# Product keys: each head's softmax total taken as the accumulated output of its selection, reciprocals and diagonals made by pairs of heads

**Profiler page.** How to read it: one execution, slowest core, us unless ns; L and a number is a source line. 1 busy time by engine, 2 the same in 40 slices (tenths; PEclk the granted TensorE clock), 3 DMA queues, 4 the chain that set the end, 5 groups by cost and what they waited for, 6 DMA issues and landing times. The chain is left out here.

```text
span 2074.2 us, 45383 instructions
## 1 busy us (share of the span) xinstructions
PE 1798.6 (87%) x13820; PEld 1321.4 (64%) x13820; DVE 1283.9 (62%) x2907; ACT 1041.9 (50%) x2161; POOL 690.5 (33%) x648
## 2 busy tenths in 40 slices
PE   5679899788999997998999999899769879999654
PEld 3557655688888884886787588588645533333554
DVE  5633467528898876664665666566478767775432
ACT  4133346236666656554654655555327426666222
POOL 2000011027777753452352254235111031110065
PEclk9879989889999998999999999999879969999767
DMA  2300000000000000000000000000030000000022
GB/s 74 137 1 0 0 1 0 1 1 1 1 1 1 1 1 1 2 1 3 2 1 2 2 2 1 2 2 1 1 111 1 1 1 1 1 1 1 1 60 60
DMA packets 18809, 25.10 MB, mean 12 GB/s; under 512 B 2043, under 2 KB 15807, under 8 KB 17855
## 3 DMA queue, kind: packets, MB, share of 16 engines
q1 hardware_dynamic: 17599, 20.66, 2.9%
q0 software_dynamic: 1024, 2.10, 0.4%
HBM read 17.64 MB, written 5.11 MB: 11 GB/s over the span
## 5 line engine op out<-in xcount | busy, mean ns | idle before, releaser
L1961 DVE TENSOR_REDUCE l2x_neg_max<-ps 128x1 f32<-128x589 f32 x256 | 195.7, 766 | 169.2 <-PE ps L1771 166.7
L1350 POOL TENSOR_TENSOR l1f_sums<-l1f_sim 128x2048 f32<-128x2048 f32 x64 | 238.3, 3735 | 104.7 <-DVE l1f_chosen L1499 88.9
L1383 PE MATMUL ps<-l1f_diagonal,l1f_chosen 128*128 128x128 f32 x2048 | 239.5, 277 | 24.6 <-DVE l1f_chosen L1499 15.3
L1383 PEld LDWEIGHTS ps<-l1f_diagonal,l1f_chosen 128*128 128x128 f32 x2048 | 234.5, 193 | 35.5 <-DVE l1f_chosen L1499 18.1
L1799 PE MATMUL ps<-ident,product_keys 128*128 128x128 f32 (+1 forms) x1280 | 200.6, 280 | 6.0 <-DVE l2x_probsT L1967 3.6
L1911 ACT COPY l2x_probsT<-ps 128x256 f32<-128x256 f32 x256 | 95.7, 374 | 217.4 <-PE ps L1799 216.3
L1903 ACT ACTIVATE product_keys<-ps,l2x_neg_max 128x589 f32<-128x589 f32 x256 | 194.4, 759 | 7.4 <-DVE l2x_neg_max L1961 4.1
L1696 POOL TENSOR_TENSOR l2x_q_low<-early_experts,l2x_q_high 64x512 fp32r<-64x512 f32 x128 | 162.6, 1270 | 91.9 <-ACT l2x_q_high L1877 66.7
L2525 DVE TENSOR_REDUCE l3f_neg_max<-ps 128x2 f32<-128x1024 f32 x128 | 153.8, 1223 | 62.6 <-PE ps L2410 59.1
L1499 DVE SCALAR_TENSOR_TENSOR l1f_chosen<-l1f_sums,l1f_top,ps 128x1024 f32<-128x1024 f32 x128 | 157.5, 1272 | 33.5 <-ACT ps L1447 32.7
L1816 PE MATMUL ps<-l2x_probsT,product_keys 128*64 128x128 f32 (+1 forms) x2560 | 168.2, 277 | 6.3 <-ACT l2x_probsT L1911 3.4
(11 more groups left out here) (435 smaller groups left out, 3428.3 us busy)
## 6 DMA issues: line engine op xcount, KB each, us to landing
early_experts<-in_l0f_w SPq DMA_DIRECT2D x2, 1024.0 KB
early_experts<-in_l3f_w SPq DMA_DIRECT2D x1, 2048.0 KB, 7.6
product_keys<-in_l3f_w SPq DMA_DIRECT2D x1, 2048.0 KB, 12.7
sorted_rows<-zeros SPq DMA_DIRECT2D x1, 1472.0 KB, 16.6
l3m_rows<-sorted_rows SPq DMA_DIRECT2D x4, 320.0 KB, 4.3
product_keys<-in_l1f_wq SPq DMA_DIRECT2D x1, 1024.0 KB, 7.6
product_keys<-in_l1f_wqT SPq DMA_DIRECT2D x1, 1024.0 KB, 9.1
sorted_y<-l3m_y SPq DMA_DIRECT2D x2, 512.0 KB, 3.2
```

Source lines behind the costliest of these rows:

```text
L1350: nc.gpsimd.tensor_tensor(sums[:, n % SUM_SLOTS].rearrange("p h (i j) -> p h i j", i=K), sim[:, t % 2, h:h + 2, :].unsqueeze(3).broadcast_ ...
L1383: ins = nc.tensor.matmul(TURNED[:, c * P:(c + 1) * P], chosen[:, n % CHOSEN_SLOTS, h % 2, c * P:(c + 1) * P], diagonal[:, t % 2, h, :], st ...
L1961: nc.vector.tensor_reduce(neg_max[:, u % 2:u % 2 + 1], S(u), AX.X, ALU.max, negate=True).then_inc(maxed, 1)
```

**Old kernel.**

| | us |
|---|---|
| time, median of 3 (2082.04 to 2083.95) | 2083.19 |
| the profiled execution: its time, its span | 2076.07, 2074.2 |
| busy in the whole span: TensorE, VectorE, ScalarE, GpSimd | 1798.6, 1283.9, 1041.9, 690.5 |
| 648 to 668 us, within the changed loop: the same engines, of 20 us | 19.27, 17.63, 12.65, 14.90 |
| from one tile's last pair on TensorE to the next tile's (601.13 to 620.34) | 19.21 |
| granted TensorE clock, 488 to 768 us | 1.00 |

**Task.**

```python
def _L1_ffn_ref(x, w_q, bn_gamma, bn_beta, keys, down_embed, up_embed):
    H, KD, TOPK, NUM_KEYS = 8, 128, 8, 32
    q = jnp.einsum('bnd,de->bne', x, w_q)
    q = (q - mean) * jax.lax.rsqrt(var + BN_EPS) * bn_gamma + bn_beta
    q = q.reshape(b, n, 2, H, KD).transpose(2, 0, 1, 3, 4)
    sim = jnp.einsum('pbnhd,hkpd->pbnhk', q, keys)
    sx, ix = jax.lax.top_k(sim[0], TOPK)
    sy, iy = jax.lax.top_k(sim[1], TOPK)
    all_scores = (sx[..., :, None] + sy[..., None, :]).reshape(b, n, H, TOPK * TOPK)
    all_indices = (ix[..., :, None] * NUM_KEYS + iy[..., None, :]).reshape(b, n, H, TOPK * TOPK)
    scores, pk = jax.lax.top_k(all_scores, TOPK)
    indices = jnp.take_along_axis(all_indices, pk, axis=-1)
    wd, wu = down_embed[indices], up_embed[indices]
    h = gelu_new(jnp.einsum('bnd,bnhkd->bnhk', x, wd))
    h = jax.nn.softmax(scores, axis=-1) * h
    return jnp.einsum('bnhk,bnhkd->bnd', h, wu)
```

**Patch.** The total of a head's softmax is now the accumulated output of the instruction that selects (`accum_out` of the 1024 kept exponentials). The subtraction, the small exponential and the reduction over the top eight fall away. The reciprocal is taken behind each pair of heads, once the selection of the pair has been written, and ScalarE writes the two diagonals of a pair behind the first exponentials of the following pair; those of a tile's last pair come behind the first exponentials of the next tile, ahead of `take_scores`. TensorE waits for the diagonals pair by pair.

```diff
--- before.py
+++ after.py
@@ -1315,17 +1315,16 @@
         fold_keys(k, sim_weights, sim_shift)
         sim, ranked = sb("sim", [P, 2, 2 * H, K]), sb("ranked", [P, 2 * H, TOP])
         pair_sums, top = sb("pair_sums", [P, H, TOP * TOP]), sb("top", [P, 2, H, TOP])
-        neg_max, top_exp = sb("neg_max", [P, 2, H]), sb("top_exp", [P, H, TOP])
-        total, inv_total = sb("total", [P, H]), sb("inv_total", [P, 2, H])
+        neg_max, total, inv_total = sb("neg_max", [P, 2, H]), sb("total", [P, 2, H]), sb("inv_total", [P, 2, H])
         diagonal = sb("diagonal", [P, 2, H, P])
         sums, chosen = sb("sums", [P, SUM_SLOTS, 2, E]), sb("chosen", [P, CHOSEN_SLOTS, 2, E])
         mixed = sb("mixed", [P, E])
         homes = (k.places["early_experts"][:], k.XN[:].rearrange("p t d -> p (t d)"), k.places["product_keys"][:], sb("active", [P, 6 * E])[:])
         active = [home[:, at * E:(at + 1) * E] for home in homes for at in range(home.shape[1] // E)]
         assert len(active) == T
-        (own, multiplied, sim_ready, shifted, top_ready, inv_ready, diag_ready, sums_ready, exp_ready, chosen_ready, turned,
+        (own, multiplied, sim_ready, top_ready, inv_ready, diag_ready, sums_ready, exp_ready, chosen_ready, turned,
          h_ready, active_ready, mixed_ready, out_ready, added, negated) = [k.sem("l1f_" + n) for n in (
-            "own", "multiplied", "sim_ready", "shifted", "top_ready", "inv_ready", "diag_ready", "sums_ready", "exp_ready",
+            "own", "multiplied", "sim_ready", "top_ready", "inv_ready", "diag_ready", "sums_ready", "exp_ready",
             "chosen_ready", "turned", "h_ready", "active_ready", "mixed_ready", "out_ready", "added", "negated")]
 
 
@@ -1371,8 +1370,8 @@
 
                 def turn_weights(t, p):
                     n = t * PAIRS + p
+                    pe.wait_ge(diag_ready, n + 1)
                     if p == 0:
-                        pe.wait_ge(diag_ready, t + 1)
                         if t >= 1:
                             pe.wait_ge(mixed_ready, t)
                         else:
@@ -1416,19 +1415,18 @@
                     act.wait_ge(multiplied, t + 1)
                     if t >= 2:
                         act.wait_ge(sums_ready, (t - 1) * PAIRS)
-                        act.wait_ge(shifted, t - 1)
+                        act.wait_ge(top_ready, t - 1)
                     nc.scalar.copy(sim[:, t % 2].rearrange("p g k -> p (g k)"), ps[:, SIM, :]).then_inc(sim_ready, 1)
 
-                def top_exponentials(t):
-                    act.wait_ge(shifted, t + 1)
-                    nc.scalar.activation(top_exp[:], top_exp[:], ACT.Exp).then_inc(top_ready, 1)
+                def negate(t):
+                    act.wait_ge(top_ready, t + 1)
                     nc.scalar.activation(neg_max[:, t % 2, :], top[:, t % 2, :, 0], ACT.Copy, scale=-1.0).then_inc(negated, 1)
 
-                def diagonals(t):
-                    act.wait_ge(inv_ready, t + 1)
-                    if t >= 2:
+                def diagonals(t, p):
+                    act.wait_ge(inv_ready, t * PAIRS + p + 1)
+                    if p == 0 and t >= 2:
                         act.wait_ge(turned, (t - 1) * PAIRS)
-                    for h in range(H):
+                    for h in (2 * p, 2 * p + 1):
                         ins = nc.scalar.activation(diagonal[:, t % 2, h, :], k.ident[:], ACT.Copy, scale=inv_total[:, t % 2, h:h + 1])
                     ins.then_inc(diag_ready, 1)
 
@@ -1452,17 +1450,20 @@
                     activate(t)
                     if t == 1:
                         take_scores(1)
-                top_exponentials(0)
+                negate(0)
                 act.wait_ge(active_ready, T)
                 for t in range(T):
                     exponentials(t, 0)
-                    diagonals(t)
+                    if t >= 1:
+                        diagonals(t - 1, PAIRS - 1)
                     if 1 <= t < T - 1:
                         take_scores(t + 1)
                     for p in range(1, PAIRS):
                         exponentials(t, p)
+                        diagonals(t, p - 1)
                     if t + 1 < T:
-                        top_exponentials(t + 1)
+                        negate(t + 1)
+                diagonals(T - 1, PAIRS - 1)
 
             @block.vector
             def _(dve):
@@ -1478,16 +1479,12 @@
                     chain(nc.vector.tensor_tensor(pair_sums[:].rearrange("p h (a b) -> p h a b", a=TOP),
                                                   ranked[:, 0:H, :].unsqueeze(3).broadcast_to([P, H, TOP, TOP]),
                                                   ranked[:, H:2 * H, :].unsqueeze(2).broadcast_to([P, H, TOP, TOP]), ALU.add))
+                    if t >= 2:
+                        dve.wait_ge(negated, t - 1)
                     for h in range(H):
                         ins = nc.vector.max(top[:, t % 2, h, :], pair_sums[:, h, :])
-                    chain(ins)
-                    nc.vector.tensor_tensor(top_exp[:], top[:, t % 2], top[:, t % 2, :, 0].unsqueeze(2).broadcast_to([P, H, TOP]),
-                                            ALU.subtract).then_inc(shifted, 1)
-
-                def invert(t):
+                    ins.then_inc(top_ready, 1)
                     dve.wait_ge(top_ready, t + 1)
-                    chain(nc.vector.tensor_reduce(total[:], top_exp[:], AX.X, ALU.add))
-                    nc.vector.reciprocal(inv_total[:, t % 2], total[:]).then_inc(inv_ready, 1)
 
                 def choose(t, p):
                     q = t * PAIRS + p
@@ -1498,7 +1495,11 @@
                         dve.wait_ge(exp_ready, n + 1)
                         nc.vector.scalar_tensor_tensor(out=chosen[:, q % CHOSEN_SLOTS, h % 2, :], in0=sums[:, q % SUM_SLOTS, h % 2, :],
                                                        scalar=top[:, t % 2, h, TOP - 1:TOP], in1=exponential_banks(n), op0=ALU.is_ge,
-                                                       op1=ALU.mult).then_inc(chosen_ready, 1)
+                                                       op1=ALU.mult, accum_out=total[:, t % 2, h:h + 1]).then_inc(chosen_ready, 1)
+                    if t >= 2:
+                        dve.wait_ge(diag_ready, q - 2 * PAIRS + 1)
+                    dve.wait_ge(chosen_ready, 2 * q + 2)
+                    nc.vector.reciprocal(inv_total[:, t % 2, 2 * p:2 * p + 2], total[:, t % 2, 2 * p:2 * p + 2]).then_inc(inv_ready, 1)
 
                 def mix(t):
                     dve.wait_ge(turned, (t + 1) * PAIRS)
@@ -1514,7 +1515,6 @@
 
                 rank_keys(0)
                 rank(0)
-                invert(0)
                 for t in range(T):
                     choose(t, 0)
                     if t >= 1:
@@ -1526,8 +1526,6 @@
                     if t + 1 < T:
                         rank(t + 1)
                     choose(t, 3)
-                    if t + 1 < T:
-                        invert(t + 1)
                     if t % NT == 0 and t > 0:
                         add(t // NT - 1)
                 mix(T - 1)
```

**After the run.** Slower: a run takes 3.2% more time than it did.

The changed kernel took 2146.2 us (median of four, 2140.48 to 2152.69), beside 2082.61 us for the kernel before on the same chip: a ratio of 1.0318 (95% interval 1.0283 to 1.0354), 63.6 us more. The profiled execution took 2140.48 us, its span 2138.7 us, where the kernel before had 2076.07 and 2074.2.

A forecast was written before the change was run, and what follows sets the result against it. The prediction took TensorE to bound the loop and summed 2083 - 17 (saved idle time) + 49 (gap before the first pair) + 28 (held-up addition) + 6 (start and accumulation) = 2149 us, range 2112 to 2175.

The forecast's parts named there:

- The saving of 1.15 us a tile: TensorE's idle time before the last pair goes with VectorE's subtraction: 1.15 us a tile, 17 us over 15 tiles.
- The 6 us set aside for the start and the accumulated output: Allowance of about 6 us added to the forecast time for the kernel's start and for accumulation.
- The gap of 3.5 us behind the similarity product: TensorE idles 3.5 us in each of 14 tiles until ScalarE writes the first pair's diagonals: +49 us.
- The hold-up of the addition: GpSimd starts first and holds VectorE's addition of the key pairs up by about 3.5 us: +28 us over 15 tiles.
- the wait ahead of the last pair: Last selection, next exponentials and diagonals come about 1.9 us after TensorE wants them: +28 us over 15 tiles.
- the sum: Whole forecast for the changed kernel: 2083 - 17 + 49 + 28 + 6 = 2149 us.
- the step "if the gaps lower the clock, about 2170 us": Case in which TensorE's idle gaps also lower its clock: the kernel takes about 2170 us.
- the kernel without the hold-up: Case in which GpSimd does not hold up VectorE's addition of the key pairs: about 2117 us.
- the one sign that the prediction gave for a faster kernel: First pair's diagonals ready when the similarity product ends, so only the 1.15 us counts: about 2066 us; faster 0.03.

**Why the prediction came out right, and where its terms were off.**

**The main cause.** The change made the kernel 63.6 us slower, 2146.2 us by the median, through two places in the order of the queues and not through the work that it adds. First, ScalarE writes the first pair's diagonals behind a copy that waits for TensorE's similarity product at the end of the tile before, so TensorE waits 3.34 us in each of 14 tiles. Second, a reciprocal of 0.17 us, which waits until the selection ahead of it has been written, stands ahead of VectorE's addition of the key pairs and lets GpSimd start first, so that the addition takes 4.08 us instead of 0.68. With that reciprocal moved behind the next tile's ranking and the copy behind the first pair's diagonals, and all of the new work kept, the kernel took 2069.4 us, 9.5 us less than the kernel before, and a tile 18.26 us instead of 23.84.

**The saving of 1.15 us a tile** was that TensorE's wait ahead of the last pair would go with VectorE's subtraction. It was right as a size: with the two orders mended a tile is 0.95 us shorter than before. In the changed kernel itself the new waits outweighed it. The 6 us set aside for the start and the accumulated output came from no row, and less than 2 us of them are seen: the first pair starts 0.5 us later than before, and of the 66.1 us by which the loop grew 14 tiles at 4.63 us are 64.8.

**The gap of 3.5 us behind the similarity product** was read from the order of ScalarE's queue and from durations of the old timeline: a copy, two exponentials, two diagonals. The trace shows 3.34 us of waiting and 0.16 us of a lost overlap in every one of 14 tiles. This was right in place and size.

**The hold-up of the addition** was predicted from a subtraction that had ended just when GpSimd's addition did, and from the reciprocal, which would let GpSimd start first. The changed trace shows GpSimd starting at 620.13 and VectorE at 620.24, for 4.08 us instead of 0.68, so 3.4 us longer where about 3.5 was foreseen; with the reciprocal moved away VectorE is first and takes 0.69 us, and GpSimd takes 4.02 instead of 3.64 us. By the Trainium skill (SBUF — State Buffer, "Who interferes with whom") an instruction of VectorE with two SBUF inputs contends with one of GpSimd that reads SBUF for a pair of ports that is an exclusive lock, and the order of issue decides which of the two blocks. Both traces agree, in both orders. What the prediction did not name is the reciprocal's wait: it waits until the selection has been written, as GpSimd does, and starts at 620.16, so that VectorE comes second even before the reciprocal's own time counts. With the reciprocal moved, the addition starts 0.08 us before that selection ends. That the wait weighs more than the 0.17 us is an estimate from these rows, as no run has one without the other.

**What was mis-sized: the wait ahead of the last pair, and the clock.** The prediction took 1.9 us a tile for that wait (28 us in all) and left the clock at its full level; a lower clock was to come on top, at about 2170 us. The trace shows 0.54 us of wait, and a clock that fell to its lower level (granted 0.50, that is 1.2 of 2.4 GHz) in every one of the 14 tiles, which made the first two pairs 1.73 us longer (9.04 instead of 7.31; behind a wait of the same length, but with the clock held, they took 7.41 us). Together that is 2.27 us, near the 1.9 foreseen. The two aren't independent, and this is why the sum held while the clock fell: the time that TensorE lost to the clock came out of the time that it would have waited for the held-up addition. With extra products that kept the clock up through the first two pairs these took 7.41 us and the wait grew to 2.16 us; the kernel took 2152.1 us, not less. In the first two pairs the clock counted only with the addition no longer held up: then the kernel took 2124.9 us with the clock falling in 8 of 14 tiles, and 2111.8 us with the extra products holding it. In the last pair, which comes behind the held-up addition, a fall counts in full: with only the copy moved a tile took 21.53 us with the clock held there and 23.17 with it fallen. So the step "if the gaps lower the clock, about 2170 us" was wrong in its adding up for this kernel. For the kernel without the hold-up the prediction said 2117 us, where its own terms give 2121 (2083 - 17 + 49 + 6); at a clock that held it was 2111.8, beside 2078.94 for the kernel before.

That the sum came within 3 us is in part luck. Saving and hold-up together were put at 11 us, and the last pair's shorter wait and the slower first pairs cost 15.7 us (14 times 1.73 less 0.61); that shortfall and the 6 us that hardly came cancel.

**What the sum did not say.** It added the gap and the hold-up as if each could be taken back for its price, 49 and 28 us. They lie on one circle of waits that runs round once a tile: TensorE's similarity product, ScalarE's copy and exponentials, VectorE's selections and its addition held up by GpSimd, the last selection, ScalarE's exponentials and diagonals, and TensorE's last pair, which the next similarity product follows. The hold-up's order mended alone gave back 17.6 us, and the copy's place mended alone 12.2 us, though both together gave back 73.1 us: with one of them gone, TensorE still waits for the other, and with it the clock falls in part of the tiles. So the one sign that the prediction gave for a faster kernel, at about 2066 us, was not enough: with only the copy moved the first pair's diagonals were ready when the similarity product ended, and the kernel took 2129.2 us.

**What to carry to other kernels.**

When an operand is made later or in smaller pieces, look at what stands ahead of the new writer in its engine's queue: a copy that waits for the consumer's own last product can turn an overlapped loop into a circle of waits, here one of 23.84 us a tile. In such a circle a gap and a held-up instruction hide each other, and so does a slower clock ahead of a wait; mend all of them before judging whether the work itself was worth it. And a short instruction put between two others, with the wait that it brings along, can decide which of VectorE and GpSimd starts first: here a reciprocal of 0.17 us made an addition 3.4 us longer.

**What the runs showed of the hardware that was not expected.**

In these runs the length of the wait alone did not decide whether TensorE's clock fell. Behind the same wait of 3.34 us it fell in 14 of 14 tiles of the changed kernel, but in 8 of 14 with the reciprocal moved; behind about 3.0 us in 9 of 14 (with only the copy moved), and behind about 2.1 us in 2 of 14 (with the gap filled by extra products, the addition still held up). Behind the waits of 1.1 us that the extra products left ahead of the first pair it held in all 28 tiles of the two kernels that have them (7.41 us for the first two pairs). A fall cost about 1.5 to 1.6 us, once 2.7 us (10.12 instead of 7.41 us). What decides between two equal waits isn't settled by these runs.

The accumulated output costs VectorE little: the selection takes 1.28 us as before (1.27), and the trace shows a separate read of the accumulator of 0.08 us at the end of each, during which the next selection already starts.
